# The last inverses on ScalarE's queue, and the shared expert's weights ahead of the routed ones

## The chip, the cores and the metric

The kernel runs on one core of a Trainium2 chip. The metric is the device time of one execution in microseconds (us). A core has five engines with an instruction stream each: TensorE (PE in the profile, with its weight loads as PEld), VectorE (DVE), ScalarE (ACT), GpSimd (POOL) and SyncE (SP), which here only issues transfers. Each works off its own stream in program order, and they meet through semaphores. A transfer is issued by an engine and then carried out by 16 DMA engines; each issuing engine has a queue of its own (SP's is q1 in the profile, POOL's is q0, ScalarE's is q10).

## What is computed

Four residual stages on 4 x 1024 tokens of width 256, each on the layer-normalised x; the change is at the seam between the third and the fourth:

```python
x = L0_attn_a_x                          # (4, 1024, 256)
x = x + memory(layernorm(x))             # a recurrent associative memory in chunks of 64
x = x + ffn(layernorm(x))                # mixture of experts
x = x + attention(layernorm(x))          # 16 heads, then the output projection
x = x + ffn(layernorm(x))                # the same mixture of experts, same weights

# attention: softmax(q k^T / sqrt(16)) v, heads side by side, then
out = out.transpose(0, 2, 1, 3).reshape(b, n, -1) @ Wo.T + bo

# ffn: 8 experts, 2 per token, and a shared one; hidden width 352
combine = ...                            # softmax weights of the two best experts
out = sum_e combine[t, e] * (silu(x w_gate[e]) * (x w_up[e])) w_down[e]
out = out + sigmoid(x . shared_gate) * (silu(x sw_gate) * (x sw_up)) sw_down
```

## The kernel before

The 4096 tokens are 32 tiles (NT) of 128. The kernel runs its stages one after the other, with a barrier of all engines between them; in a stage every engine has its own block of instructions.

**The softmax sums.** The attention's scores phase leaves the values unnormalised in OT, and divides afterwards. Per group of 4 heads (GROUP) it sends the sums to `den`, VectorE inverts them (`invert_sums`, L1808), the inverses are stored to DRAM (`inverses_out`, L1813, 128 partitions of 2 x 32 values), and four transfers bring them back, each spread over 16 rows (`inverses_back`, L1821), so that POOL can multiply a whole pair of groups of OT by them (`scale_pair`, L1831). For the last group this happens inside the next stage.

**The projection** (`out_projection_phase`, L2441). For each tile t TensorE multiplies OT by Wo into one of four PSUM banks (BANKS; L2530). Even tiles: VectorE adds the bank to X. Odd tiles: ScalarE copies the bank to one of two y tiles (L2485), POOL adds that to X (L2473). Tile t can start when the bank of tile t - 4 has been emptied. VectorE also gathers the statistics of the normalisation, for which it waits for POOL's sums (`y_added`). Tiles from 24 (LAST_SCALED) on hold the last batch and wait for the last scaling. SP issues, in this order: the shared expert's gate and up columns with the router's (`first_loads`, L2672), the last inverses out and back, and then all else of the experts' weights (`own_loads`: L2675, and L2563 and L2564 in `load_down`). POOL first zeroes the partitions of W_down that no weights fill (L2668), and scales the last pair after tile 11 (SCALE_AT).

**The second expert phase** (`ffn_phase`, which is also the second stage of the kernel). ScalarE first waits for `weights_loaded`, that is for all four loads (16 * 4), then copies the router (L326) and casts the shared weights to the rounded high part (`shared_high`, L327); VectorE subtracts for the rest (`shared_rest`, L470). In its first four steps (LOOK) the phase runs tiles through the shared expert and prepares the routed weights in the same manner: `weights_high` on ScalarE (L338), `weights_rest` on VectorE (L479). L487 normalises rows, L674 is the product of the gated hidden row, one per step.

Of the kernel before, what the change touches and what calls it, by code (L numbers as in the profile page):

```python
# [13 lines left out]
P = 128  # L14
B, S, D = 4, 1024, 256
TOKENS = B * S
NT = TOKENS // P
KD = D // P
E, TOPK, I = 8, 2, 352
# [12 lines left out]
GU = 2 * I  # L32
# [21 lines left out]
                         start=True, stop=True)  # L54


def ffn_phase(nc, tag, X, stats, mv, rstd, eps, known, ident, ones, work, W, weights_loaded, xn_d, ys, out=None, next_loads=None):

# [9 lines left out]
    with ctx:  # L70
        sb = lambda n, s, d=F32: ctx.enter_context(nc.sbuf_tensor(f"{tag}_{n}", s, d))
        sem = lambda n: new_semaphore(nc, sems, f"{tag}_{n}")
# [246 lines left out]
        def _(act):  # L319
# [14 lines left out]

            def weights_high(i):

                e, k = divmod(i, KD)
                nc.scalar.copy(H[:, k, e * GU:(e + 1) * GU], W["gate_up"][:, k, e * GU:(e + 1) * GU]).then_inc(w_high, 1)  # L338

# [1295 lines left out]
GROUP = 4  # L1635
NG = HEADS // GROUP
# [174 lines left out]
def inverses_out(sp, n, b, g):  # L1811
    sp.wait_ge(n.inverse_ready, before(b, g, 1) + 1)
    sp.dma_start(n.den_d[b, g].rearrange("h r (a x) -> (r a) h x", x=CELLS), n.inverse[:, :, :]).then_inc(n.inverse_out, 16)  # L1813


def inverses_back(sp, n, b, g):
    sp.wait_ge(n.inverse_out, before(b, g, 16) + 16)
    if g % SIDES == 0 and (b, g) != (0, 0):
        sp.wait_ge(n.scaled, before(b, g, 1) // SIDES)
    for r in range(GROUP):  # L1820
        sp.dma_start(n.over_rows[side_rows(g, r), :].rearrange("p (h t) -> p h t", h=2),  # L1821
                     n.den_d[b, g, :, r, :][None, :, :].to_broadcast([HD, 2, HALF])).then_inc(n.inverse_back, 16)

# [371 lines left out]

MAX_T = SLOTS - LEAD
INVERT_AT = 4
SCALE_AT = 11


def units_before(b, g, s):
# [239 lines left out]
def out_projection_phase(nc, tag, X, stats, mv, rstd, eps, ones, wo, weights_loaded, n, OT, first_loads, own_loads, own_zeros):  # L2441
# [4 lines left out]
    with ctx:  # L2446
        sb = lambda n, s, d=F32: ctx.enter_context(nc.sbuf_tensor(f"{tag}_{n}", s, d))
        sem = lambda n: new_semaphore(nc, sems, f"{tag}_{n}")
# [11 lines left out]
        @block.sync  # L2460
        def _(sp):
            first_loads(sp)
            inverses_out(sp, n, B - 1, NG - 1)
            inverses_back(sp, n, B - 1, NG - 1)
            own_loads(sp)

        @block.gpsimd
# [9 lines left out]
        @block.scalar  # L2477
        def _(act):
            nc.scalar.preload_act_table(ACT.Sqrt)
            for t in range(NT):  # L2480
                if by_pool(t):
                    act.wait_ge(y_done, t + 1)
                    if t // 2 >= 2:
                        act.wait_ge(y_added, t // 2 - 1)
                    nc.scalar.copy(y[t // 2 % 2][:, :], psY[t % BANKS][:, 0:D]).then_inc(y_copied, 1)  # L2485
                if t == FIRST + 3:
                    act.wait_ge(var_done, 1)
                    nc.scalar.activation(rstd[:, 0:FIRST], mv[:, 0:FIRST, 1], ACT.Sqrt, bias=eps[:, :]).then_inc(std_done, 1)
# [47 lines left out]
def memory_moe_attention_moe_kernel(nc, x, m0T, w1T, w2T, rates_w, rates_b, gate_w, gate_b,  # L2536
# [3 lines left out]
    with ctx:  # L2540
# [3 lines left out]
        X = alloc(ctx, "X", [P, NT, D])  # L2544
# [10 lines left out]
        v_d = nc.dram_tensor("values", [B, P, QT, HEADS * VC], F32).ap()  # L2555

        sem = lambda n: ctx.enter_context(nc.semaphore(n))
        x_loaded = [sem(f"x_loaded{q}") for q in range(B + 1)]; memory_loaded = sem("memory_loaded"); moe_loaded = sem("moe_loaded"); experts_loaded = sem("experts_loaded")
        attention_loaded = sem("attention_loaded"); wqk_loaded = sem("wqk_loaded"); zero_ready = sem("zero_ready")
        ident_ready = sem("ident_ready"); wo_loaded = sem("wo_loaded")  # L2560

        def load_down(sp, down, loaded):
            sp.dma_start(down[:, 0:I // P, :, :], down_a).then_inc(loaded, 16)  # L2563
            sp.dma_start(down[0:I % P, I // P, :, :], down_b).then_inc(loaded, 16)  # L2564

        wqk_at = nc.sbuf_base
        Wqk = nc.alloc_sbuf_tensor_at("Wqk", [P, KD, 2 * D], F32, offset=wqk_at)
# [20 lines left out]
        with first_half:  # L2588
# [13 lines left out]
            def later_loads(sp):  # L2602
                for dst, src in ((M0, m0T), (W1, w1T), (W2, w2T), (Rw, rates_w)):
                    sp.dma_start(dst[:, :, :], src).then_inc(memory_loaded, 16)
                sp.dma_start(Rb[ROWS:, :], rates_b).then_inc(memory_loaded, 16)
                sp.dma_start(Gw[:, :], gate_w).then_inc(memory_loaded, 16)
                sp.dma_start(Gb[:, :], gate_b.to_broadcast([P, 1])).then_inc(memory_loaded, 16)
                sp.dma_start(W["gate_up"][:, :, :], gate_up).then_inc(moe_loaded, 16)
                sp.wait_ge(zero_ready, 1)
                load_down(sp, W["down"], moe_loaded)  # L2610

            with nc.Block() as block:
                @block.sync
# [13 lines left out]
                def _(pool):  # L2627
# [5 lines left out]
            memory_phase(nc, "mem", X, x_loaded, stats, mv, eps, ident, ones, work, M0, W1, W2, (memory_loaded, 16 * 7), Rw, Rb, Gw, Gb, later_loads)  # L2633
            memory.close()
            ffn_phase(nc, "moe1", X, stats, mv, rstd, eps, [t for t in range(NT) if t % (NT // B) < EARLY_TILES], ident, ones, work, W,
                      (moe_loaded, 16 * 3), xn_d, ys, None, attention_weights)

        attention = ExitStack()
        with attention:
# [18 lines left out]
        with second_half:  # L2658
# [11 lines left out]

            def first_loads(sp):
                sp.dma_start(W["gate_up"][:, :, E * GU:], gate_up[:, :, E * GU:]).then_inc(experts_loaded, 16)  # L2672

            def own_loads(sp):
                sp.dma_start(W["gate_up"][:, :, 0:E * GU], gate_up[:, :, 0:E * GU]).then_inc(experts_loaded, 16)  # L2675
                sp.wait_ge(zero_ready, 2)
                load_down(sp, W["down"], experts_loaded)

            out_projection_phase(nc, "out", X, stats, mv, rstd, eps, ones, Wo, (wo_loaded, 16), sums, OT, first_loads, own_loads, own_zeros)
            projection.close()  # L2680
            ffn_phase(nc, "moe2", X, stats, mv, rstd, eps, range(NT - 1), ident, ones, work, W, (experts_loaded, 16 * 4), xn_d, ys, out)


# [43 lines left out]
```

## Time and profile before

| | |
|---|---|
| median of three runs | 1849.02 us (1844.06 to 1854.81) |
| the profiled execution | 1846.47 us |
| its span, first to last instruction | 1844.5 us |
| TensorE busy | 1765.5 us (96%) |
| VectorE busy | 1318.3 us (71%) |
| ScalarE busy | 1098.6 us (60%) |
| POOL busy | 424.9 us (23%) |

The stages lie in the span as follows: the memory and its statistics up to 202 us, the first expert phase from 203.0, the attention until 1390, the projection from 1390.2 to 1422.5, the second expert phase from 1423.2 to the end. Times in views are counted from the first instruction of the span. A busy share says how long an engine had an instruction under way; which engine holds up a stage is read from who waits for whom there. TensorE's clock is granted in two levels, 1.2 GHz (0.50 in the profile) and 2.4 GHz (1.00).

### The profile page before, as it was taken

The numbers are of one execution on the slowest core, as the hardware profiler recorded it, in microseconds if no ns is written. First come the engines' busy times: TensorE is split into PE (matmuls) and PEld (weight loads), VectorE is DVE, ScalarE is ACT, GpSimd is POOL, SyncE is SP. The second block draws the span as 40 slices with busy tenths as digits, with TensorE's granted clock in tenths as the row PEclk, the third lists the DMA queues.
The fourth block names the chain that finished last, engine by engine and source line by source line (L and its number), as shares of the span: only waits on it lengthen the run. The fifth ranks groups of instructions, "written<-read, shape, count | busy, mean of one in ns | idle before, by whom it ended". The sixth has DMA issues, their size and how long they took to land. (4 is left out here: it accounts for less than half of the span.)

```text
span 1844.5 us, 38589 instructions
## 1 busy us (share of the span) xinstructions
PE 1765.5 (96%) x13302; PEld 1249.3 (68%) x13302; DVE 1318.3 (71%) x2625; ACT 1098.6 (60%) x2323; POOL 424.9 (23%) x472
## 2 busy tenths in 40 slices
PE   7999899999999888999999999999997999999998
PEld 5677789999999665333333333333335899999997
DVE  7667678544445888899999999999904787444445
ACT  4222445444445454788888888888882644444443
POOL 4122101455553300000000000000103003555551
PEclk9999999999999899899999999999999999999999
DMA  8000211222225598322222222221006311222228
GB/s 320 1 1 1 75 52 36 66 78 77 78 78 153 153 265 216 85 58 69 66 71 62 55 54 66 69 67 29 14 14 230 103 36 43 78 78 78 75 72 279
DMA packets 100842, 161.45 MB, mean 88 GB/s; under 512 B 48884, under 2 KB 71156, under 8 KB 94836
## 3 DMA queue, kind: packets, MB, share of 16 engines
q1 hardware_dynamic: 82732, 116.36, 21.3%
q0 software_dynamic: 17856, 42.60, 8.4%
q8 instruction: 117, 1.92, 0.5%
q14 instruction: 65, 0.53, 0.1%
q10 hardware_dynamic: 72, 0.03, 0.0%
HBM read 100.74 MB, written 53.22 MB: 83 GB/s over the span
## 5 line engine op out<-in xcount | busy, mean ns | idle before, releaser
L2305 ACT ACTIVATE att_scores_pt<-att_scores_psE 128x512 f32<-128x512 f32 x1024 | 557.0, 597 | 71.5 <-PE att_scores_psE L1722 14.5
L1740 DVE TENSOR_REDUCE att_mx<-att_scores_psS 128x1 f32<-128x1024 f32 x472 | 573.2, 1223 | 18.0 <-PE att_scores_psS L1722 18.0
L1722 PE MATMUL att_scores_psE<-att_qs,att_ks 50*128 50x512 f32 x1024 | 376.0, 447 | 3.9 <-DVE att_scores_psO L2337 3.9
L1722 PE MATMUL att_scores_psS<-att_ks,att_qs 48*128 48x512 f32 x944 | 346.9, 448 | 0.0
L2391 PE MATMUL att_scores_psO<-att_scores_pt,att_va 128*17 128x256 f32 x4096 | 322.1, 387 | 9.3 <-ACT sums_osb L2313 8.9
L1722 PEld LDWEIGHTS att_scores_psE<-att_qs,att_ks 50*128 50x128 f32 x1024 | 153.2, 186 | 218.9 <-ACT att_scores_pt L2305 193.1
L2391 PEld LDWEIGHTS att_scores_psO<-att_scores_pt,att_va 128*17 128x17 f32 x4096 | 68.9, 95 | 196.9 <-issue 98.4
L865 PE MATMUL moe_ps<-W_rest,moe_srcT_high 128*128 (+2 forms) x824 | 200.7, 325 | 0.0
L658 DVE TENSOR_TENSOR moe_hidT_rest<-moe_ps,moe_hidT_high 128x384 fp32r<-128x384 f32 x142 | 79.2, 558 | 156.5 <-ACT moe_hidT_high L377 156.5
L283 POOL DMA_INDIRECT expert_rows<-work,moe_slots_i x142 | 140.2, 987 | 205.3 <-ACT work L399 184.8
L274 POOL DMA_INDIRECT work<-normalised_rows,moe_slots_i x142 | 138.6, 976 | 124.2 <-DVE moe_slots_i L639 79.3
L356 ACT CAST moe_srcT_high<-moe_ps 128x256 fp32r<-128x256 f32 x206 | 76.9, 373 | 144.2 <-PE moe_ps L786 144.2
L865 PE MATMUL moe_ps<-moe_gate_up_high,moe_srcT_high 128*128 x568 | 149.5, 344 | 0.0
L372 ACT ACTIVATE moe_hid<-moe_ps 128x352 f32<-128x352 f32 x206 | 95.6, 464 | 88.0 <-PE moe_ps L865 88.0
L865 PEld LDWEIGHTS moe_ps<-W_rest,moe_srcT_high 128*128 128x128 f32 x824 | 145.1, 190 | 0.1
L1722 PEld LDWEIGHTS att_scores_psS<-att_ks,att_qs 48*128 48x128 f32 x944 | 141.3, 186 | 0.3 <-DVE att_mx L1740 0.3
L865 PE MATMUL moe_ps<-moe_gate_up_high,moe_srcT_rest 128*128 x568 | 138.0, 324 | 0.0
L674 DVE TENSOR_TENSOR moe_hid<-moe_hid,moe_ps 128x352 f32<-128x352 f32 x206 | 106.6, 517 | 31.4 <-PE moe_ps L865 31.3
L399 ACT ACTIVATE work<-moe_ps,moe_y_weight 128x256 f32<-128x256 f32 x142 | 67.4, 475 | 97.1 <-PE moe_ps L909 96.3
L786 PE MATMUL moe_ps<-ident,work 128*128 128x128 f32 x524 | 102.5, 279 | 5.3 <-DMA W_down<-in_down_b_dram 3.5
L653 DVE SCALAR_TENSOR_TENSOR moe_pick<-work,moe_pick 128x2 f32<-128x2 f32 x142 | 22.9, 161 | 114.1 <-PE moe_ps L865 114.1
L886 PE MATMUL moe_ps<-ident,moe_hid 128*128 128x128 f32 x618 | 101.4, 273 | 0.0
(325 smaller groups left out, 2969.4 us busy)
## 6 DMA issues: line engine op xcount, KB each, us to landing
query_key_parts<-att_qkv_parts SPq DMA_DIRECT2D x128, 128.0 KB, 2.4
work<-expert_rows SPq DMA_DIRECT2D x12, 1024.0 KB, 7.4
normalised_rows<-work SPq DMA_DIRECT2D x64, 128.0 KB, 1.9
att_qs<-query_key_parts SPq DMA_DIRECT2D x32, 256.0 KB, 3.3
att_ks<-query_key_parts SPq DMA_DIRECT2D x32, 256.0 KB, 3.2
W_gate_up<-in_gate_up_dram SPq DMA_DIRECT2D x1, 6346.0 KB, 26.6
W_gate_up<-in_gate_up_dram SPq DMA_DIRECT2D x1, 5632.0 KB, 17.7
W_down<-in_down_a_dram SPq DMA_DIRECT2D x2, 2304.0 KB, 28.3
```

Source lines behind the costliest of these rows:

```text
L274: nc.gpsimd.indirect_dma_start(out=src[u][:, :], out_offset=None, in_=xn_d, in_offset=bass.IndirectOffsetOnAxis(ap=slots_i[:, j, 0:1].bitc ...
L283: nc.gpsimd.indirect_dma_start(out=ys, out_offset=bass.IndirectOffsetOnAxis(ap=slots_i[:, j, 1:2].bitcast(U32), axis=0), in_=yb[j % 2][:, ...
L372: nc.scalar.activation(hid[u][:, 0:I], psG[u][:, 0:I], ACT.Silu).then_inc(silu_done, 1)
L658: nc.vector.tensor_tensor(hidT_rest[:, :, :].rearrange("p k t -> p (k t)"), psH[:, 0:IP], hidT_high[:, :, :].rearrange("p k t -> p (k t)") ...
L674: nc.vector.tensor_tensor(hid[u][:, 0:I], hid[u][:, 0:I], psU[u][:, 0:I], ALU.mult).then_inc(hid_ready, 1)
L786: last = nc.tensor.transpose(bank[:, k * P:(k + 1) * P], u[:, k * P:(k + 1) * P], ident[:, :])
L865: last = nc.tensor.matmul(bank[u][:, 0:width], rows[:, k, :], weights(k), start=(not rows_rest and not weights_rest and k == 0), stop=(row ...
L886: last = nc.tensor.transpose(psH[:, k * P:(k + 1) * P], hid[u][:, k * P:(k + 1) * P], ident[:, :])
L1722: return nc.tensor.matmul(out, stationary, moving, start=True, stop=True, tile_position=(r // OF_SIDE * ROWS_OF_SIDE, 0), skip_group_check ...
L1740: return nc.vector.tensor_reduce(a.mx[g % 2][:, r, q:q + 1], bank[:, :, :].rearrange("p h k -> p (h k)"), AX.X, ALU.max)
L2305: nc.scalar.activation(pt[s % 2][:, r, :], psE[exps_bank(b, g, use)][:, :], ACT.Exp, scale=HD ** -0.5).then_inc(p_ready, 1)
L2391: last = nc.tensor.matmul(psO[32 * r:32 * r + VC, cols], va[g][:, kt, r * VC:(r + 1) * VC], pt[s % 2][:, r, cols], start=(kt == 0 and part ...
```

## The change

SP in the projection issues the shared expert's part of everything (gate, up, router, and now its down weights too) and directly after it the routed experts' part; it no longer handles the inverses. The two parts are counted by two semaphores, `experts_loaded` (3 transfers) and the new `routed_loaded` (3 transfers). In the second expert phase ScalarE waits at its start only for the first, and for the second ahead of the first `weights_high`. In the first expert phase both names stand for the same semaphore and count.

The last inverses are stored from ScalarE's queue after its copy of tile 3 (INVERSES_AT), and brought back by the same queue, one transfer after each of the copies of tiles 7, 9, 11 and 13; ahead of the first of them, ScalarE waits for the store. POOL scales after tile 15 instead of 11.

```diff
--- before.py
+++ after.py
@@ -54,7 +54,7 @@
                          start=True, stop=True)
 
 
-def ffn_phase(nc, tag, X, stats, mv, rstd, eps, known, ident, ones, work, W, weights_loaded, xn_d, ys, out=None, next_loads=None):
+def ffn_phase(nc, tag, X, stats, mv, rstd, eps, known, ident, ones, work, W, weights_loaded, routed_loaded, xn_d, ys, out=None, next_loads=None):
 
 
 
@@ -334,6 +334,8 @@
 
             def weights_high(i):
 
+                if i == 0:
+                    act.wait_ge(*routed_loaded)
                 e, k = divmod(i, KD)
                 nc.scalar.copy(H[:, k, e * GU:(e + 1) * GU], W["gate_up"][:, k, e * GU:(e + 1) * GU]).then_inc(w_high, 1)
 
@@ -1813,11 +1815,11 @@
     sp.dma_start(n.den_d[b, g].rearrange("h r (a x) -> (r a) h x", x=CELLS), n.inverse[:, :, :]).then_inc(n.inverse_out, 16)
 
 
-def inverses_back(sp, n, b, g):
+def inverses_back(sp, n, b, g, some=range(GROUP)):
     sp.wait_ge(n.inverse_out, before(b, g, 16) + 16)
     if g % SIDES == 0 and (b, g) != (0, 0):
         sp.wait_ge(n.scaled, before(b, g, 1) // SIDES)
-    for r in range(GROUP):
+    for r in some:
         sp.dma_start(n.over_rows[side_rows(g, r), :].rearrange("p (h t) -> p h t", h=2),
                      n.den_d[b, g, :, r, :][None, :, :].to_broadcast([HD, 2, HALF])).then_inc(n.inverse_back, 16)
 
@@ -2195,7 +2197,8 @@
 
 MAX_T = SLOTS - LEAD
 INVERT_AT = 4
-SCALE_AT = 11
+INVERSES_AT = 3
+SCALE_AT = 15
 
 
 def units_before(b, g, s):
@@ -2460,8 +2463,6 @@
         @block.sync
         def _(sp):
             first_loads(sp)
-            inverses_out(sp, n, B - 1, NG - 1)
-            inverses_back(sp, n, B - 1, NG - 1)
             own_loads(sp)
 
         @block.gpsimd
@@ -2483,6 +2484,10 @@
                     if t // 2 >= 2:
                         act.wait_ge(y_added, t // 2 - 1)
                     nc.scalar.copy(y[t // 2 % 2][:, :], psY[t % BANKS][:, 0:D]).then_inc(y_copied, 1)
+                    if t == INVERSES_AT:
+                        inverses_out(act, n, B - 1, NG - 1)
+                    if 0 <= t // 2 - INVERSES_AT // 2 - 2 < GROUP:
+                        inverses_back(act, n, B - 1, NG - 1, [t // 2 - INVERSES_AT // 2 - 2])
                 if t == FIRST + 3:
                     act.wait_ge(var_done, 1)
                     nc.scalar.activation(rstd[:, 0:FIRST], mv[:, 0:FIRST, 1], ACT.Sqrt, bias=eps[:, :]).then_inc(std_done, 1)
@@ -2555,13 +2560,13 @@
         v_d = nc.dram_tensor("values", [B, P, QT, HEADS * VC], F32).ap()
 
         sem = lambda n: ctx.enter_context(nc.semaphore(n))
-        x_loaded = [sem(f"x_loaded{q}") for q in range(B + 1)]; memory_loaded = sem("memory_loaded"); moe_loaded = sem("moe_loaded"); experts_loaded = sem("experts_loaded")
+        x_loaded = [sem(f"x_loaded{q}") for q in range(B + 1)]; memory_loaded = sem("memory_loaded"); moe_loaded = sem("moe_loaded"); experts_loaded = sem("experts_loaded"); routed_loaded = sem("routed_loaded")
         attention_loaded = sem("attention_loaded"); wqk_loaded = sem("wqk_loaded"); zero_ready = sem("zero_ready")
         ident_ready = sem("ident_ready"); wo_loaded = sem("wo_loaded")
 
-        def load_down(sp, down, loaded):
-            sp.dma_start(down[:, 0:I // P, :, :], down_a).then_inc(loaded, 16)
-            sp.dma_start(down[0:I % P, I // P, :, :], down_b).then_inc(loaded, 16)
+        def load_down(sp, down, some, loaded):
+            sp.dma_start(down[:, 0:I // P, some, :], down_a[:, :, some, :]).then_inc(loaded, 16)
+            sp.dma_start(down[0:I % P, I // P, some, :], down_b[:, some, :]).then_inc(loaded, 16)
 
         wqk_at = nc.sbuf_base
         Wqk = nc.alloc_sbuf_tensor_at("Wqk", [P, KD, 2 * D], F32, offset=wqk_at)
@@ -2607,7 +2612,7 @@
                 sp.dma_start(Gb[:, :], gate_b.to_broadcast([P, 1])).then_inc(memory_loaded, 16)
                 sp.dma_start(W["gate_up"][:, :, :], gate_up).then_inc(moe_loaded, 16)
                 sp.wait_ge(zero_ready, 1)
-                load_down(sp, W["down"], moe_loaded)
+                load_down(sp, W["down"], slice(0, E + 1), moe_loaded)
 
             with nc.Block() as block:
                 @block.sync
@@ -2633,7 +2638,7 @@
             memory_phase(nc, "mem", X, x_loaded, stats, mv, eps, ident, ones, work, M0, W1, W2, (memory_loaded, 16 * 7), Rw, Rb, Gw, Gb, later_loads)
             memory.close()
             ffn_phase(nc, "moe1", X, stats, mv, rstd, eps, [t for t in range(NT) if t % (NT // B) < EARLY_TILES], ident, ones, work, W,
-                      (moe_loaded, 16 * 3), xn_d, ys, None, attention_weights)
+                      (moe_loaded, 16 * 3), (moe_loaded, 16 * 3), xn_d, ys, None, attention_weights)
 
         attention = ExitStack()
         with attention:
@@ -2670,15 +2675,16 @@
 
             def first_loads(sp):
                 sp.dma_start(W["gate_up"][:, :, E * GU:], gate_up[:, :, E * GU:]).then_inc(experts_loaded, 16)
+                sp.wait_ge(zero_ready, 2)
+                load_down(sp, W["down"], slice(E, E + 1), experts_loaded)
 
             def own_loads(sp):
-                sp.dma_start(W["gate_up"][:, :, 0:E * GU], gate_up[:, :, 0:E * GU]).then_inc(experts_loaded, 16)
-                sp.wait_ge(zero_ready, 2)
-                load_down(sp, W["down"], experts_loaded)
+                sp.dma_start(W["gate_up"][:, :, 0:E * GU], gate_up[:, :, 0:E * GU]).then_inc(routed_loaded, 16)
+                load_down(sp, W["down"], slice(0, E), routed_loaded)
 
             out_projection_phase(nc, "out", X, stats, mv, rstd, eps, ones, Wo, (wo_loaded, 16), sums, OT, first_loads, own_loads, own_zeros)
             projection.close()
-            ffn_phase(nc, "moe2", X, stats, mv, rstd, eps, range(NT - 1), ident, ones, work, W, (experts_loaded, 16 * 4), xn_d, ys, out)
+            ffn_phase(nc, "moe2", X, stats, mv, rstd, eps, range(NT - 1), ident, ones, work, W, (experts_loaded, 16 * 3), (routed_loaded, 16 * 3), xn_d, ys, out)
 
 
 def kernel(**inputs):
```

## Rows read from the trace of the kernel before

**Rows 1.** Chain that ended last, in order of time: start us, us, what.

```profile
1401.57 26.44 DMA W_down<-in_down_b_dram
```

**Rows 2.** Timeline, second expert phase: start us, us, engine, line, operation [idle before, releaser].

```profile
1423.22 1.48 DVE L487 TENSOR_SCALAR work<-X,mv,rstd 128x256 f32<-128x256 f32 x3 [0.74 <-PEq L47]
...
1428.03 0.20 ACT L326 COPY moe_router<-W_gate_up 128x10 f32<-128x10 f32 x1 [7.14 <-DMA W_down<-in_down_b_dram]
...
1430.35 0.89 DVE L470 TENSOR_TENSOR W_rest<-W_gate_up,moe_shared_high 128x714 fp32r<-128x714 f32 x1
...
1435.91 0.52 DVE L674 TENSOR_TENSOR moe_hid<-moe_hid,moe_ps 128x352 f32<-128x352 f32 x1 [0.56 <-PE moe_ps L865]
...
1444.97 0.52 DVE L674 TENSOR_TENSOR moe_hid<-moe_hid,moe_ps 128x352 f32<-128x352 f32 x1
```

**Rows 3.** Timeline of SP's queue in the projection.

```profile
1390.18 0.65 SPq L2672 DMA_DIRECT2D W_gate_up<-in_gate_up_dram  x1
1396.97 0.38 SPq L1813 DMA_DIRECT2D sums_inverses<-sums_inverse  x1
1398.56 1.71 SPq L1821 DMA_DIRECT2D sums_over_rows<-sums_inverses  x4
1400.31 0.58 SPq L2675 DMA_DIRECT2D W_gate_up<-in_gate_up_dram  x1
```

**Rows 4.** Timeline of the projection, other engines.

```profile
1390.19 2.01 POOL L2668 MEMSET W_down<- 32x2304 f32 x1 [53.90 <-POOLq L47]
...
1392.06 28.42 PE L2530 MATMUL out_psY<-Wo,work 128*128 128x256 f32 x128
...
1399.77 0.37 ACT L2485 COPY out_y<-out_psY 128x256 f32<-128x256 f32 x1 [1.35 <-PE out_psY L2530]
...
1404.36 2.36 POOL L1831 TENSOR_TENSOR work<-work,sums_over_rows 128x1024 f32<-128x1024 f32 x1
...
1405.82 0.42 DVE L2494 TENSOR_TENSOR X<-X,out_psY 128x256 f32<-128x256 f32 x1 [0.50 <-PE out_psY L2530]
```

**Rows 5.** DMA queues in 1397 to 1398, then 1405 to 1406: packets, MB, share.

```profile
q1 hardware_dynamic: 146, 0.01, 9.2%
...
q1 hardware_dynamic: 20, 0.45, 104.5%
```

**Rows 6.** Timeline of VectorE in the first expert phase.

```profile
211.66 0.52 DVE L674 TENSOR_TENSOR moe_hid<-moe_hid,moe_ps 128x352 f32<-128x352 f32 x1 [0.31 <-PE moe_ps L865]
...
222.90 0.51 DVE L674 TENSOR_TENSOR moe_hid<-moe_hid,moe_ps 128x352 f32<-128x352 f32 x1
```

**Rows 7.** Busy us by stretch: PE, PEld, DVE, ACT, POOL, granted clock, DMA share, GB/s.

```profile
1390.00:1392.00 2.00, 1.77 (x2) 0.84 (x3) 0.00 (x0) 1.28 (x1) 1.81 (x1) 0.50 0.21 26
1392.00:1394.00 2.00, 2.00 (x8) 1.62 (x7) 0.27 (x1) 0.00 (x0) 0.20 (x1) 0.68 0.88 321
1428.00:1430.00 2.00, 1.95 (x4) 0.82 (x4) 0.90 (x1) 1.97 (x6) 0.00 (x0) 0.50 0.02 8
217.00:219.00 2.00, 2.00 (x10) 2.00 (x9) 0.23 (x1) 0.56 (x3) 0.00 (x0) 0.50 0.56 197
```

**Rows 8.** Line L1769: issue duration ns min/median/max, first and last start us.

```profile
L1769 ACTq DMA_DIRECT2D att_qs<-att_mxT x4: 621/624/1245, 729.8 to 732.3; - x4
```

**Rows 9.** DMA issues: queue, count, KB each, median us from issue to landing.

```profile
W_gate_up<-in_gate_up_dram SPq DMA_DIRECT2D x1, 5632.0 KB, 17.7
...
sums_over_rows<-sums_inverses SPq DMA_DIRECT2D x64, 64.0 KB, 2.7
...
sums_inverses<-sums_inverse SPq DMA_DIRECT2D x16, 16.0 KB, 2.5
...
sums_inverses<-sums_inverse SPq DMA_DIRECT2D x1, 16.0 KB, 1.6
```

**Rows 10.** DMA queues in 597 to 598: packets, MB, share of 16 engines.

```profile
q1 hardware_dynamic: 39, 0.32, 79.0%
q0 software_dynamic: 38, 0.04, 24.0%
```

## What the change is predicted to do

> **What bounds the kernel now.** I first read the chain that ended last, around the projection. From 1401.57 to 1428.01 it is no engine at all but the transfer of W_down [rows 1], and the second expert phase follows right behind it. The reader should see that ScalarE's first instruction of that phase, the copy of the router at L326, starts at 1428.03 after 7.14 us of idleness that this DMA ended, while VectorE had begun the same phase at 1423.22 [rows 2]. So the phase opens at 1423.2 and its first 4.8 us are lost to weights. Then SP's own queue: the shared expert's gate and up weights leave at 1390.18, and the 5632 KB of the routed ones only at 1400.31, because SP stands in program order behind the last inverses: out at 1396.97, back by four DMAs from 1398.56 [rows 3]. The transfers are late since they start late. The projection itself is TensorE's: VectorE's even tiles follow its pace (tile 14 at 1405.82), and POOL's 2.36 us of scaling at 1404.36 did not hold it [rows 4].
>
> **Shared weights first, routed right behind.** SP no longer waits for the inverses. It waits for POOL's zeros, over at 1392.20 [rows 4], and nothing but loads is queued behind that wait. Five issues of 0.4 to 0.65 us [rows 3] follow, the routed gate and up being the third, so it leaves at about 1393.5 instead of 1400.31. All bytes are the same; the routed part took 27.7 us from 1400.31 to the end at 1428.01 [rows 1, 3], so it now ends near 1422, with the 352 KB of shared down weights ahead of it (0.8 us at the 0.45 MB per us of [rows 5]). Whether the shared weights are there is no question any more; the added wait before the first weights_high holds ScalarE's later casts, VectorE's L479 and TensorE behind it, but that point comes about 6 us into the phase, after 1429, so the wait costs nothing.
>
> What is late next is VectorE. Before, L326 at 1428.03 led to the second L470, ended at 1431.24 [rows 2]. With weights there, VectorE is busy with three L487 until 1.5 us after the phase opens; then come L470 (0.9 us), the source's rest (0.42) and L470 again (0.89), so that point falls 3.7 us after the opening: 1423.2 + 3.7 = 1426.9, a **gain of 4.3 us**, not 4.8.
>
> **What the phase may give back.** The first expert phase opens with its weights long loaded. There the first and second L674 lie 211.66 and 222.90, 11.24 us apart [rows 6]; in the second phase 1435.91 and 1444.97, 9.06 us [rows 2]. The windows say why: the first phase drops to a granted 0.50, the 1.2 GHz level, at 217 to 219, after TensorE had been idle part of the time in front of ScalarE's and VectorE's opening; the second phase has its slow stretch early, 1428 to 1430, after the wait for weights [rows 7], where other engines were last anyway. Opened like the first, the second phase may pay the same **2.2 us**. Bounds 0 and 2.2; I take 2.2, as an opening with loaded weights is in the trace just once, and it has it.
>
> **The inverses on ScalarE's queue.** Five issues move to ScalarE. The only ACT-queue issues in the trace took 0.62 us, one 1.25; SP took 0.38 for the store and 0.43 for each return [rows 3, 8]. Per two tiles ScalarE has 1.35 us free [rows 4], so their issue is hidden. The **wait** is another matter. After copying tile 7 (ends 1400.14 [rows 4]) ScalarE waits for the inverses to have reached DRAM, and queued behind that wait stand its copies of tiles 9, 11 and so on. TensorE has four banks: tile 13 wants the bank of tile 9. Tile 14 is done at 1405.82 and a tile takes 0.86 us (28.42 us of L2530, less its slow start, over 32 tiles), so tile 13 started at 1404.1. The cover therefore ends when the store lands later than about 1403.1 (0.62 us for the next issue, 0.37 for the copy). The store leaves at 1397.0 as now [rows 3], ScalarE having just copied tile 3: it has 6.1 us.
>
> In the trace this store took 1.6 us here and 2.5 in the median of its 16 [rows 9], always on SP's queue, with no bulk load beside it. Now the bulk load runs from about 1395 on. Where two queues have work, the trace shows how the engines share: in the microsecond 597 to 598 q1 moved 39 packets of 8 KB and q0 38 of 1 KB [rows 10], one for one, whatever their size; a dozen of the microseconds of 597 to 607 and 1826 to 1832, where both have work throughout, look like that. A routed gate and up packet is a row of 22.5 KB; 20 of them per us [rows 5] over 16 engines are 0.8 us each, and on the slowest engine (17.7 us to landing [rows 9], less 1 us to start, over 16 packets) 1.04. The store is 128 x 2 pieces of 128 bytes and 16 completions, 17 packets per engine; alone, 146 of the 272 passed before 1398 [rows 5]. One for one, it needs 17 turns. The engines start on routed rows near 1395.9 (issue 1393.5, 1 us to start, the shared rows ahead) and the store joins at 1398, when 13 or 14 of 16 rows are left per engine: 13 turns at 1.0 us (near the slow end, since the wait ends with the slowest engine) and 4 beside 8 KB rows at 0.41 us (16 engines by 39 pairs [rows 10]) are 14.6 us. It lands near **1412.6**, with bounds 1398.6 (as when alone) and 1413.2 (turns of 1.04); I take the late end because the only row with two full queues is of that kind.
>
> Then: issue 0.62, copy of tile 9 0.37, tile 13 at 1413.6 instead of 1404.1, **9.5 us late**. TensorE comes out of that idleness at the lower clock level, as at 1390 to 1394 (0.50 and 0.68 over 2 us each [rows 7]): 1 + 0.6 = **1.6 us** lost; bounds 0 and 1.6. The four returns follow one per odd tile beside 8 KB packets, three packets an engine, so each lands about 1 us over its median of 2.7 [rows 9]; the last, issued near 1415, is there by 1419, the scaling done by 1421.5, and tile 24 is due at about 1424.8: hidden. If the store is quick, the last return is issued at 1405.4 to 1406 and lands by 1409, POOL reaches its scaling at 1408.5, and tile 24 (1413.6) waits neither for it nor for tile 20's sum: the move of the scaling from tile 11 to 15 costs nothing until the return is about 0.6 us later than 1408.5.
>
> **Sum**, against the profiled execution (1846.5, its span 1844.5 and 2.0 around it): +9.5 +1.6 -4.3 +2.2 = +9.0, so **1855.5**. With the bounds of the last three terms and a landing from 1411 on, 1851 to 1857. The profiled execution stands 2.5 below the median of the three runs (1849.0; 1844.1 to 1854.8), so the same sum from the median reads 1858; I keep 1855.5, and the range allows for the other.
>
> **Rivals.** *A, the forecast*, chance 0.52. *B, the small packets pass* (0.30): if a ScalarE packet does not wait a full row's turn, the store lands before 1403.1, the projection ends as it does now, and the result is 1846.5 - 4.3 + 2.2 = 1844.4, or 1842.2 without the slow stretch. For it: the four ACT-queue transfers at 729.8 to 732.3 [rows 8] ran beside SP's stores, and nothing in the trace waits long for them. Against it: those stores were of small rows, and the even shares above [rows 10]. This is the case on the other side; it decides at a landing 6.1 us after issue. *C, turns of many packets* (0.10): if a queue keeps an engine for a batch, the 17 packets go in one turn after at most one batch of rows; nine rows are 7.5 to 9 us, half of it on average, so the store lands near 1403 to 1407 and the sum lies between 1844.4 and about 1850; I put 1847. The even shares [rows 10] speak against it, as a batch would show as unequal numbers. The Trainium skill says this, in DMA: Bandwidth & Descriptors, section Queues, rings and completion order: an engine goes round the queues that have work, and empties a whole packet, typically some 9 to 17 descriptors, before it switches. The trace agrees with the going round; its 39 against 38 records, of unlike size, do not look like batches. *D, the store stands behind all of SP's descriptors* (0.08): it lands with the load, near 1421; tile 13 at 1422, 18 late, 1864. That the routed wait stalls ScalarE needs a load later than 1429, which only D comes near.
>
> **How the numbers follow.** Half a per cent, 9.2 us, is about what a measurement here can tell: faster is below 1839.8, slower above 1858.3. A reaches over the upper bound in some 4 of 10 of its chances (median against profile, turns), D always; B reaches below the lower one rarely. So faster 0.03, same 0.68, slower 0.29. The range of 8 in 10 takes in A, B and C and leaves D and the edges: 1842 to 1861; A alone 1850 to 1860.
>
> **What would show it.** On ScalarE in the projection, the gap before the copy of tile 9 and what ended it (A: 11 to 13 us, the store's DMA; B: under 2); the store's microseconds to landing (A 14 to 16, B under 6, D over 20); L2530's first-to-last time (28.4 now, 39 to 40 in A); L326 right at the phase's opening with no DMA before it in every case; the two first L674 of the second phase 9.1 or 11.2 us apart. A store that lands in 2 to 6 us makes the forecast wrong by some 11 us.

## The result: 0.4% slower, and where the time went

The changed kernel takes 1854.68 us in the median of 20 runs (1848.54 to 1862.56), the kernel before 1848.32 in as many (1843.72 to 1860.09): a ratio of 1.004, with a 95% interval of 1.0026 to 1.0054. That is 0.8 us under the forecast of 1855.5, inside the range and inside half a per cent. The profiled execution after took 1854.1 us, its span 1852.1, against 1846.5 and 1844.5 before, so the two profiles lie 7.6 us apart, and they are compared here.

First the timeline of the projection after (start us, us, engine, line, operation, idle before and its releaser):

```profile
1388.45 0.65 SPq L2677 DMA_DIRECT2D W_gate_up<-in_gate_up_dram  x1
...
1390.33 12.94 PE L2535 MATMUL out_psY<-Wo,work 128*128 128x256 f32 x52
...
1391.74 0.55 SPq L2682 DMA_DIRECT2D W_gate_up<-in_gate_up_dram  x1
...
1396.20 0.40 ACTq L1815 DMA_DIRECT2D sums_inverses<-sums_inverse  x1
...
1410.95 0.34 ACTq L1823 DMA_DIRECT2D sums_over_rows<-sums_inverses  x1
1411.39 0.37 ACT L2486 COPY out_y<-out_psY 128x256 f32<-128x256 f32 x1 [12.02 <-DMA sums_inverses<-sums_inverse]
...
1411.81 19.52 PE L2535 MATMUL out_psY<-Wo,work 128*128 128x256 f32 x76 [8.53 <-ACT out_y L2486]
...
1419.78 2.35 POOL L1833 TENSOR_TENSOR work<-work,sums_over_rows 128x1024 f32<-128x1024 f32 x1 [1.27 <-DMA sums_over_rows<-sums_inverses]
```

The routed weights leave SP 3.3 us after the first load of the stage, where it was 10.1 us before [rows 3]. The price is in ScalarE's copy of tile 9: it stood 12.02 us, and what ended that was the store of the inverses. TensorE had no free bank for tile 13 and stood 8.53 us. Counted from the first load of the stage (1390.18 before, 1388.45 after, so the stage itself began 1.7 us earlier for reasons that lie ahead of the change), tile 13 is 9.4 us late. Only 8.5 of these are the wait. The other 0.9 had gathered before it: the stage opens at a granted 0.50, and this lasted until 5.0 us after the first load, against 3.1 before [rows 7], so the first 13 tiles took 12.94 us instead of 12.04 (1392.06 to 1404.1).

The view of the DMA issues and queues of the same stretch says why: to the right KB each and median us to landing, then what SP's queue (q1) and ScalarE's (q10) moved in the microsecond 1401 to 1402 (packets, MB, share of 16 engines):

```profile
W_gate_up<-in_gate_up_dram SPq DMA_DIRECT2D x1, 5632.0 KB, 17.6
...
sums_over_rows<-sums_inverses ACTq DMA_DIRECT2D x4, 64.0 KB, 6.1
...
sums_inverses<-sums_inverse ACTq DMA_DIRECT2D x1, 16.0 KB, 14.7
...
q1 hardware_dynamic: 21, 0.47, 110.1%
q10 hardware_dynamic: 21, 0.00, 1.4%
```

Sixteen KB took 14.7 us, against 1.6 before [rows 9]. In one microsecond 21 packets of 22.5 KB and 21 of the store's small pieces passed: one for one, as before between other queues [rows 10]. From 1401 to 1409 each microsecond has such an equal pair, such as 18 and 18, 19 and 19, 37 and 37, 49 and 49; the last two lie where the 8 KB rows of W_down follow.

TensorE came out of that idleness at the lower clock level (busy us by stretch; the third figure from the right is the granted clock; the first line is from the stage's start, the last from the next phase):

```profile
1392.00:1394.00 2.00, 2.00 (x7) 1.62 (x6) 0.85 (x2) 0.18 (x1) 0.00 (x0) 0.63 1.10 360
...
1412.00:1414.00 2.00, 2.00 (x5) 1.63 (x6) 1.41 (x6) 0.31 (x2) 1.24 (x2) 0.50 1.10 315
1414.00:1416.00 2.00, 2.00 (x6) 1.53 (x6) 0.97 (x6) 0.29 (x1) 0.72 (x1) 0.50 0.98 227
1416.00:1417.00 1.00, 1.00 (x4) 0.81 (x3) 0.84 (x5) 0.09 (x1) 0.00 (x0) 0.50 0.78 172
1417.00:1418.00 1.00, 1.00 (x5) 0.83 (x5) 0.00 (x0) 0.58 (x2) 0.22 (x1) 0.81 0.35 115
1418.00:1420.00 2.00, 2.00 (x11) 1.77 (x10) 1.34 (x6) 0.37 (x1) 0.73 (x2) 1.00 0.04 10
...
1446.00:1448.00 2.00, 2.00 (x9) 2.00 (x9) 1.08 (x4) 0.74 (x2) 0.00 (x0) 0.50 0.36 120
```

After the wait it stayed at 0.50 for some 5.5 us although it was busy throughout, longer than the 3.1 us at the start of the stage before [rows 7]. Tiles 13 to 31 took 19.52 us, 3.1 more than the 16.4 us that the same 19 tiles took before (1404.1 to 1420.5).

The second expert phase, from its timeline after:

```profile
1434.03 0.20 ACT L326 COPY moe_router<-W_gate_up 128x10 f32<-128x10 f32 x1 [2.29 <-PEq L47]
...
1436.60 0.89 DVE L472 TENSOR_TENSOR W_rest<-W_gate_up,moe_shared_high 128x714 fp32r<-128x714 f32 x1
...
1441.57 0.52 DVE L676 TENSOR_TENSOR moe_hid<-moe_hid,moe_ps 128x352 f32<-128x352 f32 x1 [0.31 <-PE moe_ps L867]
...
1451.77 0.52 DVE L676 TENSOR_TENSOR moe_hid<-moe_hid,moe_ps 128x352 f32<-128x352 f32 x1
```

ScalarE's first copy no longer waits for a transfer; what released it is the barrier between the stages (2.29 us, PE's sequencer). The first hidden product ends its wait 7.5 us after the phase opens (1434.06), where before it took 12.7 us from 1423.2 [rows 2]: 5.2 us gained. The second product lies 10.20 us behind it, not 9.06 as before [rows 2], so 1.1 us goes back, in the slow stretch at 1446. The balance of the profiles: +9.4 (8.5 of wait, 0.9 of clock at the stage's start) +3.1 -5.2 +1.1 = +8.4. Less the 1.7 us by which the stage began earlier, and with 0.9 that lies after these points, this is the 7.6 of the spans.

### The profile page after: what moved, and what is told of

Same layout as the page of the kernel before. It is cut to its first block and busy times, and to the rows that moved or that the text cites. A ratio compares the mean times of both kernels' runs of the same rounds, so it can differ in the third digit from the quotient of the medians.

```text
span 1852.1 us, 38591 instructions
## 1 busy us (share of the span) xinstructions
PE 1767.0 (95%) x13302; PEld 1250.8 (68%) x13302; DVE 1318.2 (71%) x2625; ACT 1097.9 (59%) x2323; POOL 424.8 (23%) x472
```

## The experiments

Theory A is that of the prediction: the two queues are served one packet for one, so each of the store's 17 packets per engine waits for a row of the load (a row and a packet are called a turn below). The rivals are that the store waits for something else in the load (its bytes or its end), or that queues are served in batches. The edits are made in the changed kernel; `...` marks code left out, and each ratio is to the kernel before, with its 95% interval.

### The load in eight pieces, and in two

```diff
             def own_loads(sp):
-                sp.dma_start(W["gate_up"][:, :, 0:E * GU], gate_up[:, :, 0:E * GU]).then_inc(routed_loaded, 16)
+                for e in range(0, E, 1):          # two pieces: range(0, E, 4), e + 4
+                    some = slice(e * GU, (e + 1) * GU)
+                    sp.dma_start(W["gate_up"][:, :, some], gate_up[:, :, some]).then_inc(routed_loaded, 16)
...
-            ffn_phase(nc, "moe2", ..., (experts_loaded, 16 * 3), (routed_loaded, 16 * 3), xn_d, ys, out)
+            ffn_phase(nc, "moe2", ..., (experts_loaded, 16 * 3), (routed_loaded, 16 * 10), xn_d, ys, out)   # two pieces: 16 * 4
```

The bytes stay, the rows shrink from 22.5 KB to 2.8 or 11.3 KB.

> The changed kernel, with the routed gate and up weights loaded by eight transfers, one expert each, instead of one: rows of 2816 bytes instead of 22.5 KB, the same bytes. Theory (the DMA engines serve the two queues packet by packet, so the store's 17 packets per engine wait 17 rows): a row now takes some 0.12 us, so the store lands 3.5 to 4.5 us after its issue instead of 14.7, inside the cover of 6.1 us; TensorE has no gap at tile 13, the projection takes its old 28.4 us, and the opening of the second expert phase without the weight wait shows up as a gain: 1843.5 to 1845, some 10 us under the changed kernel. Rival (the store stands behind everything SP issued before it, or moves only with the bytes ahead of it): the bytes are the same, so the store still lands after 13 us or more and the time stays at 1853 to 1856. Rival (the load itself, not its packets, slows the projection): TensorE's gap is gone but the projection stays over 32 us.

> The changed kernel, with the routed gate and up weights loaded by two transfers of four experts: rows of 11.3 KB. Theory of turns by packet: 0.42 us a row, so 17 turns of about 0.44 and some 2.3 us to begin give 9 to 10 us to landing; that is 3 to 4 over the cover, so tile 13 is 3 to 4 us late, TensorE loses 1 to 2 more at its lower clock, and with about 4 gained at the opening the time lies at 1848 to 1851, between the two. Rival (order or bytes): 14 to 15 us to landing as in the changed kernel, 1853 to 1856.

In eight pieces it takes 1847.8 us, a ratio to the kernel before of 0.9991 (0.9973 to 1.001). Its DMA issues and the timeline of the projection:

```profile
sums_inverses<-sums_inverse ACTq DMA_DIRECT2D x1, 16.0 KB, 7.1
```

```profile
1400.74 0.37 ACT L2486 COPY out_y<-out_psY 128x256 f32<-128x256 f32 x1 [4.43 <-DMA sums_inverses<-sums_inverse]
...
1409.13 2.34 POOL L1833 TENSOR_TENSOR work<-work,sums_over_rows 128x1024 f32<-128x1024 f32 x1 [2.63 <-DMA sums_over_rows<-sums_inverses]
...
1413.54 8.74 PE L2535 MATMUL out_psY<-Wo,work 128*128 128x256 f32 x32 [2.60 <-DVE X L2499]
```

In two pieces it takes 1856.14 us, 1.004 (1.002 to 1.006). The same views (the last line is cut off where the view ends, at 1432):

```profile
sums_inverses<-sums_inverse ACTq DMA_DIRECT2D x1, 16.0 KB, 11.5
```

```profile
1407.84 11.94 PE L2535 MATMUL out_psY<-Wo,work 128*128 128x256 f32 x44 [5.28 <-ACT out_y L2486]
...
1419.82 2.34 POOL L1833 TENSOR_TENSOR work<-work,sums_over_rows 128x1024 f32<-128x1024 f32 x1 [5.51 <-DMA sums_over_rows<-sums_inverses]
...
1424.22 7.94 PE L2535 MATMUL out_psY<-Wo,work 128*128 128x256 f32 x24 [4.44 <-DVE X L2499]
```

With the same bytes in smaller rows the store lands after 7.1 or 11.5 us instead of 14.7. So it is the rows' size that counts, and the full microseconds show equal pairs again (142 packets beside 147, 36 beside 36). But both landings are later than expected, by 2.6 us at the least in eight pieces and by 1.5 in two: the store's first packets pass 3.5 to 3.8 us after its issue in all three kernels, whatever the rows. What is left of the 7.1 us is 2.5 us of turns and 0.8 for the end.

Both times missed as well, by 2.8 us at the least in eight pieces and by 5 in two, and that opened the next question. In two pieces, POOL's scaling waited 5.51 us for the returns, and TensorE stood a second time, 4.44 us, at tile 24, whose bank hangs on the sum of tile 20, which hangs on POOL. In eight pieces TensorE stood 0.95 us for tile 13 and 2.60 us at tile 24. In the changed kernel POOL's wait is 1.27 us, and TensorE does not stand for it.

### Half the store's packets

```diff
                     if t == INVERSES_AT:
-                        inverses_out(act, n, B - 1, NG - 1)
+                        act.wait_ge(n.inverse_ready, before(B - 1, NG - 1, 1) + 1)
+                        act.dma_start(n.den_d[B - 1, NG - 1].rearrange("h r (a x) -> (r a) h x", x=CELLS)[:, 0:1, :], n.inverse[:, 0:1, :]).then_inc(n.inverse_out, 16)
...
```

The kernel leaves out the second half of the store. The returns keep their number and place, and fetch the inverses of the group before.

> The changed kernel, with only the first half of the inverses stored (128 pieces and 16 completions: 9 packets per engine instead of 17); the four returns read the previous group's inverses, so the last group is scaled by wrong ones. All waits and all else stay. Theory of turns by packet: some 3.7 us until the first packet, as in the changed kernel, and 9 turns of 0.84 us: lands 10.5 to 11.5 us after issue, tile 13 about 3.5 us earlier than in the changed kernel, 1850 to 1852. Rival (the store waits for one batch of SP's rows, or for all of them, and then goes at once): the landing does not depend on its own packets, 14 to 15 us.

It took 1857.37 us in one run. Its DMA issues and timeline (cut off at 1432 again):

```profile
sums_inverses<-sums_inverse ACTq DMA_DIRECT2D x1, 8.0 KB, 12.4
```

```profile
1410.22 11.71 PE L2540 MATMUL out_psY<-Wo,work 128*128 128x256 f32 x44 [6.23 <-ACT out_y L2486]
...
1421.60 2.34 POOL L1833 TENSOR_TENSOR work<-work,sums_over_rows 128x1024 f32<-128x1024 f32 x1 [4.92 <-DMA sums_over_rows<-sums_inverses]
...
1426.01 6.28 PE L2540 MATMUL out_psY<-Wo,work 128*128 128x256 f32 x16 [4.08 <-DVE X L2504]
```

Nine packets an engine instead of 17 land 2.3 us sooner. That is 0.9 us later than the 10.5 to 11.5 expected, but what the turns say: all nine now lie beside 22.5 KB rows (7.9 us), where of the whole store's 17 some eight did (6.9 us) and nine beside 8 KB rows (3.4 us). A store that waits for the load's end would not have moved; this one lands at 1409.3, 1.7 us before the routed gate and up weights do (1411.0). The time missed the expectation for the same reason as in two pieces: the sooner the store, the more of the returns meets the load.

### TensorE kept busy while it waits

```diff
             for t in range(NT):
+                if t == 13:
+                    keep_running(nc, psR, ones, 8)
                 if t == LAST_SCALED:
```

This was to price the low clock after the wait: eight products of ones ahead of tile 13.

> The changed kernel, with eight idle products of ones (1.02 us each at full clock) put on TensorE ahead of tile 13, where it stands 8.5 us and then runs 5.8 us at a granted 0.50. Theory: the gap stays, as ScalarE still waits for the store, but TensorE comes out of it at 1.00, and tiles 13 to 31 take 16.4 to 17 us instead of 19.5; POOL's scaling then waits some 2 us longer for the returns, which may take back a part: 1851 to 1853. Rival (the 3.1 us lost after the gap are not the clock but banks that come free late): tiles 13 to 31 still take over 19 us, 1854 to 1857.

It takes 1858.71 us, 1.0056 (1.0034 to 1.0078), and not 1851 to 1853. First two stretches of its windows, then its timeline (cut off at 1432):

```profile
1412.00:1414.00 2.00, 2.00 (x9) 1.79 (x10) 1.25 (x6) 0.74 (x2) 1.81 (x3) 1.00 1.10 377
...
1426.00:1428.00 2.00, 2.00 (x6) 1.55 (x6) 1.68 (x8) 0.00 (x0) 0.00 (x0) 0.50 0.00 0
```

```profile
1403.11 7.03 PE L53 MATMUL out_psR<-ones 128*128 128x512 f32 x16
...
1411.97 9.76 PE L2537 MATMUL out_psY<-Wo,work 128*128 128x256 f32 x44 [1.84 <-ACT out_y L2486]
...
1420.76 2.34 POOL L1833 TENSOR_TENSOR work<-work,sums_over_rows 128x1024 f32<-128x1024 f32 x1 [3.47 <-DMA sums_over_rows<-sums_inverses]
...
1425.17 7.02 PE L2537 MATMUL out_psY<-Wo,work 128*128 128x256 f32 x18 [3.43 <-DVE X L2499]
```

The clock stayed at 1.00 up to tile 24, and the eleven tiles 13 to 23 took 9.76 us, against 12.49 in the changed kernel. So 2.7 of the 3.1 us are the clock's. But they were not to be had: with the tiles sooner, POOL came sooner to its scaling and waited there for the returns, and TensorE paid 3.43 us and another stretch at 0.50 at tile 24. In the changed kernel the returns stand right behind the store as the next to be late.

### The load held back until the store has landed

```diff
             def own_loads(sp):
+                sp.wait_ge(sums.inverse_out, before(B - 1, NG - 1, 16) + 16)
                 sp.dma_start(W["gate_up"][:, :, 0:E * GU], gate_up[:, :, 0:E * GU]).then_inc(routed_loaded, 16)
```

This takes ScalarE's long wait away and leaves the returns beside the load.

> The changed kernel, with SP waiting for the store's landing before it issues the routed loads; the returns stay on ScalarE's queue, one by one. Theory: the store meets no rows and lands after 1.5 to 2.5 us, ScalarE never waits and tile 13 is on time; the returns, three packets an engine, now run beside rows of 22.5 KB: 3.7 us to begin and three turns of 0.84 are 6 to 8 us each, so the last one lands some 12 us after the store, about 3 us after POOL wants it, and TensorE loses 2 to 4 us at tile 24 or 25 and 1 to 3 of clock: 1848 to 1851. Rival (only a store of many packets suffers, a return of three passes quickly): no wait on POOL, 1843.5 to 1845.5.

It takes 1854.6 us, 1.0032 (1.0015 to 1.005): above the 1848 to 1851 expected, and no better than the change as it was. Its issues and one microsecond of the queues (1409 to 1410), then the timeline:

```profile
sums_over_rows<-sums_inverses ACTq DMA_DIRECT2D x4, 64.0 KB, 11.1
...
sums_inverses<-sums_inverse ACTq DMA_DIRECT2D x1, 16.0 KB, 1.6
...
q1 hardware_dynamic: 16, 0.36, 97.7%
q10 hardware_dynamic: 16, 0.02, 6.8%
```

```profile
1390.54 21.96 PE L2535 MATMUL out_psY<-Wo,work 128*128 128x256 f32 x96
...
1417.13 2.34 POOL L1833 TENSOR_TENSOR work<-work,sums_over_rows 128x1024 f32<-128x1024 f32 x1 [9.71 <-DMA sums_over_rows<-sums_inverses]
...
1421.54 9.76 PE L2535 MATMUL out_psY<-Wo,work 128*128 128x256 f32 x32 [9.04 <-DVE X L2499]
```

The store lands after 1.6 us and the first 24 tiles run without a stop. The returns are three packets an engine each, twelve in all; they pass in turns with the 22.5 KB rows (16 beside 16), from 1402.8, some 4 us after the first issue, to 1417, and POOL waits 9.71 us for them. Each took 11.1 us in the median, not 6 to 8, and TensorE stood 9.04 us at tile 24, not 2 to 4. The wait has only moved from the store to the returns.

### The other half of the change alone

```diff
-SCALE_AT = 15
+SCALE_AT = 11
...
             first_loads(sp)
+            inverses_out(sp, n, B - 1, NG - 1)
+            inverses_back(sp, n, B - 1, NG - 1)
             own_loads(sp)
...
-                    if t == INVERSES_AT:
-                        inverses_out(act, n, B - 1, NG - 1)
-                    if 0 <= t // 2 - INVERSES_AT // 2 - 2 < GROUP:
-                        inverses_back(act, n, B - 1, NG - 1, [t // 2 - INVERSES_AT // 2 - 2])
```

The shared weights are loaded first and counted apart, and the inverses go by SP ahead of the routed load, as before the change.

> One part alone: the shared weights are loaded first and counted apart, and the inverses go out and back on SP's queue as they did before, between the shared and the routed loads, with the scaling after tile 11 again. Theory: the wait on ScalarE is what costs, the early shared weights are what gains. No gap in the projection (28.4 us), the routed weights land where they did before, some 5 us after the second expert phase has opened, ahead of the first routed cast; the phase opens without a wait, worth 4 to 5 us less about 1 at the lower clock: 1843.5 to 1845. Rival (the early opening is given back, by a slow stretch of TensorE or by the wait for the routed weights): 1847 to 1849, as before.

It takes 1845.19 us, 0.9978 (0.9957 to 0.9999), 0.2 us above the 1843.5 to 1845 expected and below the rival's 1847 to 1849. Its timeline, projection and then second expert phase:

```profile
1391.03 28.32 PE L2533 MATMUL out_psY<-Wo,work 128*128 128x256 f32 x128
...
1422.06 0.20 ACT L326 COPY moe_router<-W_gate_up 128x10 f32<-128x10 f32 x1 [2.29 <-PEq L47]
...
1429.59 0.52 DVE L676 TENSOR_TENSOR moe_hid<-moe_hid,moe_ps 128x352 f32<-128x352 f32 x1 [0.32 <-PE moe_ps L867]
1439.76 0.51 DVE L676 TENSOR_TENSOR moe_hid<-moe_hid,moe_ps 128x352 f32<-128x352 f32 x1
```

The projection takes 28.32 us without a gap, as before [rows 4]; store and returns land in 1.6 and 2.5 us; the phase opens without the weights' wait, its first hidden product 7.5 us in, as in the changed kernel. The last routed weights come 3.9 us after the opening (1426.0), and nobody waits for them. So the loss of the change lies in the inverses' path: issued by ScalarE beside the routed load, they wait for it, and issued by SP ahead of it, they do not. (ScalarE's queue by itself is not slow: with the load held back, the store landed in 1.6 us there too.) The gain lies in the load's order and count.

### The opening filled with an idle product

On top of the last kernel, one product of ones behind the first shared products, in both expert phases, meant to spare the slow stretch of the clock:

```diff
                 gate_up(n, u, SHARED, under_gate)
+                if n == 0:
+                    keep_running(nc, psG[1], ones, 1)
                 extra_logits(first + 2)
```

> The kernel with the inverses on SP's queue and the shared weights first, with one idle product of ones (1.02 us) put on TensorE in the opening of each expert phase, behind the first tile's gate and up, where it stands 0.75 us for ScalarE's copy. Theory: that idleness is what the slow stretch (0.50, some 4 us long, 7 us later) follows; with it filled the clock stays at 1.00, the first two products of the hidden row lie 9.1 us apart instead of 10.2 in the second phase and about 9.1 instead of 11.2 in the first: 1841.5 to 1843.5, 3 us better at best. Rival (the slow stretch has other idle gaps behind it): both distances stay at 10 to 11.3 us, 1845 to 1846, as the product itself costs up to 0.3 us per phase.

It takes 1843.06 us, 0.9968 (0.9952 to 0.9984). Its first two hidden products in the second phase:

```profile
1436.66 0.52 DVE L676 TENSOR_TENSOR moe_hid<-moe_hid,moe_ps 128x352 f32<-128x352 f32 x1 [0.32 <-PE moe_ps L867]
1446.58 0.51 DVE L676 TENSOR_TENSOR moe_hid<-moe_hid,moe_ps 128x352 f32<-128x352 f32 x1
```

The clock stays at 1.00 there, but the pair still lies 9.92 us apart: the 9.06 of an opening without slow stretch and 0.86 for the product. So the time lies in the expected range, but not for the expected reason, a pair 9.1 us apart. To tell which of the two kernels is the better, both ran side by side:

> The same kernel as inverses_on_sp, beside the one with the idle product on one chip, to tell which of the two is the better. If the slow stretch of the clock in the opening comes in some executions and not in others (in the first expert phase the two first hidden products lay 11.2 us apart in four of the profiles so far, counting 10.6, and 9.06 in four), and the idle product costs 0.86 us in both openings whether the stretch comes or not, then the two kernels differ by under 2 us and this one is at a ratio of 0.997 to 0.999. The rival, that the stretch nearly always comes here, puts this one 2 us or more above the filled one.

> The kernel of filled_opening once more. If the slow stretch comes and goes from execution to execution: a ratio of 0.996 to 0.998 with an interval that overlaps that of inverses_on_sp_2, and a smaller spread between executions, as its opening always takes 9.92 us between the two first hidden products. If the stretch nearly always comes without the filling: 2 us or more below inverses_on_sp_2.

The kernel takes 1843.74 us, 0.9985 (0.9966 to 1.0004), without the idle product, and 1845.18 us, 0.9987 (0.997 to 1.0004), with it. They can't be told apart. Against the expectation the spread did not shrink (1836.55 to 1852.2 without, 1839.23 to 1854.31 with), and the ratio with the product is not 0.996 to 0.998. In the second of these profiles of the filled kernel the first phase's pair lay 11.06 us apart all the same (211.61 and 222.67), so the product does not always spare the stretch. The simpler kernel is the one to keep: in its two comparisons it lies 0.15 and 0.22% below the one before, at the edge of what can be measured.

## Why the prediction came out as it did

**Mechanism: right.** One packet for one, not batches, not behind all of the load: the pairs of equal counts at three row sizes and the half store show it. (The dozen even microseconds that the prediction names in the kernel before are 12 of the 16 there; in the other four more small rows than large ones passed, at most 145 beside 30.) The Trainium skill, in DMA: Bandwidth & Descriptors, section Queues, rings and completion order, has an engine empty a packet of typically 9 to 17 descriptors before it goes to the next queue. The trace does not agree for these queues: by that the small pieces would have come in bursts, many against few in a short stretch. They come at equal counts down to the quarter of a microsecond (after, the queues in 1403.50 to 1403.75):

```profile
q1 hardware_dynamic: 6, 0.14, 125.4%
q10 hardware_dynamic: 6, 0.00, 1.6%
```

The measurement decides.

**The landing: 14.7 us against 15.6, from two errors that offset each other.** The store starts 3.7 us after its issue, not 1. So by the time its packets pass, fewer large rows are left: about eight turns beside them, not 13 (132 of its 272 packets before 1407), at 0.84 us instead of 1.0, and nine beside the 8 KB rows at 0.39, not four. 3.7 + 6.9 + 3.4 and some 0.7 for the end are the 14.7.

**Tile 13: +9.4 measured, 9.5 forecast, in part by luck.** Bank, copy and issue followed as described; the gap ahead of the copy was 12.02 us, within the 11 to 13 named. But the wait itself was 8.5 us, a microsecond less than forecast, as the store landed 0.9 us sooner. What fills the sum up to 9.4 is the longer stretch at 0.50 at the stage's start, which the prediction did not have and which is not shown to come from the change: in the other profiles of these kernels the same start is at 0.50 until 2.9 to 5.1 us after the first load.

**Low clock after the wait: 3.1 us, not 1.6.** This term was mis-sized beyond its upper bound: I took the stretch from the stage's start in one profile, where it was one of the shorter. Why it lasts now 3 and now 5 us is not shown. Kept busy, tiles 13 to 23 ran at 1.00.

**The opening: -5.2, not -4.3, and +1.1 given back, not 2.2.** The second shared rest (the end of L472) is done 3.4 us after the opening (forecast 3.7). The remaining 0.6 us I put down to TensorE, which goes through the opening at 1.00, while before it was at 0.50 from 1428 to 1434; no run tests this alone. The slow stretch that I took for a property of an opening with loaded weights comes and goes: with the inverses on SP, one and the same kernel has the pair 10.17 us apart in its first profile (the fence above) and 9.06 in its second:

```profile
1429.40 0.52 DVE L676 TENSOR_TENSOR moe_hid<-moe_hid,moe_ps 128x352 f32<-128x352 f32 x1 [0.31 <-PE moe_ps L867]
1438.46 0.51 DVE L676 TENSOR_TENSOR moe_hid<-moe_hid,moe_ps 128x352 f32<-128x352 f32 x1
```

In the first expert phase, which no edit but the filled opening touches, the pair lies 9.05 or 9.06 us apart in five of the profiles, 10.6 in one and 11.2 in three, before and after among them. Two terms were off, by 0.9 and 1.1 us in the same direction, and together they outweigh the clock's 1.5.

**The returns: hidden as forecast, by a hair, and undervalued.** They took 6.1 us, not 3.7, as they too start late beside a load: the first one's packets pass from 1415.1 on, some 4 us after its issue. POOL's 1.27 us of waiting cost TensorE nothing. But the prediction's other branch, in which a quick store has its returns by 1409 and makes 1844.4, does not follow from a quick store alone: with a quick store and the load behind it the last one was there at 1417.1, and the time stayed at 1854.6. The condition named in the prediction (free until the return is 0.6 us late) was the right one; its size was missed. For rival B to pay, returns as well as store would have had to pass the load.

**What stays open.** Why the store starts 3.5 to 3.8 us after its issue beside a load of any of the three row sizes, and in under 1 us alone, was not found. Nor what decides whether the slow stretches come and how long they last.

**The hit itself.** That the forecast lies within 0.8 us of the measured time is in part luck. The medians lie 6.4 us apart, not 9.0, and the forecast started from a profiled execution 1.8 us below the median of before. From that median (1848.3 + 9.0) it would have been 1857.3, 2.6 above the measured one; with single executions of one kernel up to 16 us apart I don't put that down to a step.

## What to carry to other kernels

A small transfer that an engine waits for cost here, beside a bulk load, its number of packets per engine times the time of one of the load's rows, and some 4 us before the first packet passed. Count its packets, not its bytes, and issue all of a chain (here store and returns) before the bulk load. Cutting the load's rows only brought the time back to that of the kernel before (1847.8 us). Where a wait is taken away, look at the next step of the same chain under the same load: here it took the whole gain. And loading first, and counting apart, what a stage's first work needs brought the 5 us of the opening without any earlier bulk load; in the medians 2.6 and 3.8 us of it are seen.

## What the hardware showed that was not expected

- Beside a load, the first packet of a new transfer on another queue passes 3.5 to 4 us after its issue, with rows of 2.8, 11.3 and 22.5 KB alike.
- After 8.5 us of idleness TensorE worked at 0.50 for some 5.5 us, busy all along. The start of the projection, the same in all these kernels, was at 0.50 until 2.9 to 5.1 us after its first load, from profile to profile.
- The same kernel ran its second opening with and without a stretch at 0.50 from profile to profile, 1.1 us apart; the first opening varied by 2.2 us in the same way.
